# One layer stack on one Trainium2 core: the first loads asked for in another order, the residual in two parts

## The chip, the cores and the metric

The kernel runs on one core of one Trainium2 chip. The metric is the device time of one execution in microseconds; the median of three runs of the kernel before is 2234.72 us (2231.57 to 2235.82). TensorE is written PE in the profile, VectorE DVE, ScalarE ACT, GpSimd POOL, SyncE SP.

## What is computed

Eight layers one after another on x of shape (16, 256, 256), each with a layer norm ahead of it and a residual add behind it. Only the first matters here. With xn = layernorm(x), ctx of shape (16, 77, 256):

```
Sim   = (xn @ w1)[:, :, None] + (ctx @ w2)[:, None, :] + (xn * w3) @ ctx^T + b_sim
A     = softmax(Sim, axis=2);  hq_hat = A @ ctx
Batt  = softmax(max(Sim, axis=2), axis=1);  hc_bar = Batt @ xn
x     = x + concat([xn, hq_hat, xn * hq_hat, xn * hc_bar]) @ W_qv + b_qv
x     = x + bit_ffn(layernorm(x))          # second layer, then six more
```

## The kernel before

Everything lives in on-chip memory from start to end: the residual `c.x` (tile `x_resid`, 32 tiles of 128 rows by 256, 4 MB), the transposed context `c.ctx_t` (1232 KB), two weight buffers `w_att` and `w_ffn`. `program` (L2847 on) calls `setup`, then one function per layer. Each of these is a block in which the five engines run their own instruction lists, tied by semaphores; at the end of a block all engines meet, so no engine begins the next block before all have left the last.

`setup` (L2703 on): SP asks for `ctx_t` (L2725), the whole `x` (L2726), the mask (L2727) and nine small constants (L2729 to L2735) and then waits until all of them are there (L2736, L2737). POOL and DVE build identity, masks and ones beside it (L2742 to L2768).

Stage one is `bidaf` (L145 on, tiles named `L0x_...`). Its SP list asks for `w_sim`, `b_sim`, `b_qv` (L195 to L197), calls `prefetch` and then asks for the context by tokens, `hq_tok` (L199, 77 partitions by 16 batches by 256). `prefetch` (in `program`) for stage one asks for `W_qv` (`load_bidaf`, L2804), then for the next stage's two weights (`load_bit`, L2811 and L2813, tile `w_ffn`), and **waits for both**, so L199 stands behind these waits.

Its compute: PE forms rows `ctx @ w2` (L209), ACT forms `keys` (L402) and `key_row` (L407) and then waits for `hq_tok` before it goes into its batch loop, DVE splits the bias (L317 to L321) and waits for `W_qv`. Then come 16 batches of two tiles, two batches ahead: layer norm on DVE (L810 to L845), four PE transposes (L853), copy `hc` on ACT (L445), scores (L224, L225), softmax, `hq_hat` (L253), and the output matmuls (L272, L277, L282, L283), whose sum DVE adds to the residual (L394). `batches` unrolls the first four steps and the last two and loops over the rest. `second(b)` means that an operation has a predecessor whose buffer it must wait for. In the code before, the three lines that order SP's part of stage one are

```python
            prefetch(sp)
            sp.dma_start(hq_tok[:, :, :], c.io["ctx"].rearrange("b s d -> s b d")).then_inc(hq_loaded, 16)
            sp.wait_ge(small_loaded, 48)
```

Of the kernel before, what the change touches and what calls it, by code (L numbers as in the profile page):

```python
# [27 lines left out]
P = 128  # L28
B, S, D = 16, 256, 256
# [10 lines left out]
def upto(b, per, k=None):  # L40

    return b * per + (per if k is None else k)
# [7 lines left out]
def exists(b):  # L50
    return not isinstance(b, int) or 0 <= b < B
# [16 lines left out]
def batches(eng, step, lead, tail=0):  # L68


    last = B - 2
    for b in range(-lead, 2):
        step(b, b % 2)
    with eng.Fori(1, last // 2) as j:
        for par in range(2):
            step(j * 2 + par, par)
    for b in range(last, B + tail):
        step(b, b % 2)
# [66 lines left out]
def bidaf(core, name, prefetch):  # L145
# [5 lines left out]
    nc, c = core.nc, core  # L151
# [4 lines left out]
    with ExitStack() as ctx:  # L156
        def sb(n, shape, dt=F32):
            return core.sb(f"{name}_{n}", shape, dt, ctx)

        def sem(n):  # L160
            return core.sem(f"{name}_{n}", ctx)
# [5 lines left out]
        hq_tok = sb("hq_tok", [S2, B, D])  # L167
# [12 lines left out]
        small_loaded, hq_loaded = sem("small_loaded"), sem("hq_loaded")  # L180
# [12 lines left out]
        @block.sync  # L193
        def _(sp):
            sp.dma_start(w_sim[:, :, :], c.io["w_sim"]).then_inc(small_loaded, 16)  # L195
            sp.dma_start(b_sim[:, :], c.io["b_sim"]).then_inc(small_loaded, 16)
            sp.dma_start(b_qv[:, :], c.io["b_qv"]).then_inc(small_loaded, 16)  # L197
            prefetch(sp)
            sp.dma_start(hq_tok[:, :, :], c.io["ctx"].rearrange("b s d -> s b d")).then_inc(hq_loaded, 16)  # L199
            sp.wait_ge(small_loaded, 48)  # L200
            sp.wait_ge(hq_loaded, 16)

        @block.tensor
        def _(pe):
            pe.wait_ge(small_loaded, 48)
            for i in range(NCOL):
                n0, n1 = i * CW, min((i + 1) * CW, B * S2)
                for k in range(KC):
                    last = pe.matmul(c.ps[0:1, i, 0:n1 - n0], w_sim[:, 1, k:k + 1], c.ctx_t[:, k, n0:n1],  # L209
                                     start=k == 0, stop=k == KC - 1)  # L210
                last.then_inc(rows_banked, 1)
# [103 lines left out]
        def _(v):  # L315
# [60 lines left out]
            def step(b, p):  # L376
                f, q, g = b + 1, 1 - p, b + 2
                if exists(g):
                    norm.dve_stats(v, g, p)
                if exists(f):  # L380
                    least(f)
                    scale_att(f, q)
                if exists(g):
                    norm.dve_xn(v, g, p, lambda e: e.wait_ge(norm.turned, upto(g - 2, 1)))
                if exists(f):
                    scale_row(f)
                    mean_hc(f, q)
                    products(f, q)
                if exists(g):
                    max_scores(g, p)  # L390
                if exists(b):
                    v.wait_ge(y_banked, upto(b, 1))
                    rows = c.x[:, bass.ds(b * TB, TB), :]
                    v.tensor_tensor(rows, rows, c.ps[:, Y_BANK, :].rearrange("p (t d) -> p t d", t=TB), ALU.add).then_inc(x_done, 1)  # L394

            batches(v, step, 2)

        @block.scalar
        def _(a):
            a.wait_ge(small_loaded, 48)  # L400
            for k in range(KC):
                a.activation(keys[:, k, :], c.ctx_t[:, k, :], ACT.Identity, scale=w_sim[:, 2, k:k + 1],  # L402
                             bias=w_sim[:, 0, k:k + 1]).then_inc(keys_done, 1)
# [2296 lines left out]
ATT = {"L1": ("W_Q", "W_K", "W_V", "W_O"), "L2": ("Wq", "Wk", "Wv", "Wo"), "L3": ("Wq", "Wk", "Wv", "Wo")}  # L2700


def setup(core):  # L2703

    nc, c, io = core.nc, core, core.io
    ctx = core.ctx
# [9 lines left out]
    c.gate_b = c.sb("gate_b", [P, 8], F32)  # L2716
    c.expert_b = c.sb("expert_b", [P, 8, D // P], F32)
    c.small_loaded = c.sem("small_loaded")
    c.x_loaded = c.sem("x_loaded")
    consts = c.consts  # L2720
    R13 = S2 - 64
    with nc.Block() as block:
        @block.sync
        def _(sp):
            sp.dma_start(c.ctx_t[:, :, :], io["ctx_t"].rearrange("(k p) n -> p k n", p=P)).then_inc(c.small_loaded, 16)  # L2725
            sp.dma_start(c.x[:, :, :], io["x"].rearrange("(t p) d -> p t d", p=P)).then_inc(c.x_loaded, 16)  # L2726
            sp.dma_start(c.mask_i[:, :, :], io["mask"].rearrange("(t p) s -> p t s", p=P)).then_inc(c.small_loaded, 16)  # L2727
            for n in ATT:
                sp.dma_start(c.att_bias_col[n][:, :, :], io[f"{n}_bias_col"]).then_inc(c.small_loaded, 16)  # L2729
            sp.dma_start(c.conv_w[:, :, :], io["conv_w"]).then_inc(c.small_loaded, 16)  # L2730
            sp.dma_start(c.conv_b[:, :], io["conv_b"]).then_inc(c.small_loaded, 16)
            sp.dma_start(c.gate_b[:, :], io["gate_b"].broadcast_to([P, 8])).then_inc(c.small_loaded, 16)
            sp.dma_start(c.expert_b[:, :, :], io["expert_b"]).then_inc(c.small_loaded, 16)
            sp.dma_start(c.gate_w[:, :, :], io["gate_w"].rearrange("(k p) e -> p k e", p=P)).then_inc(c.small_loaded, 16)
            sp.dma_start(c.router[:, :, :], io["router"].rearrange("(k p) e -> p k e", p=P)).then_inc(c.small_loaded, 16)  # L2735
            sp.wait_ge(c.x_loaded, 16)  # L2736
            sp.wait_ge(c.small_loaded, 11 * 16)  # L2737

        @block.gpsimd
        def _(g):  # L2740
# [58 lines left out]
        sp.dma_start(rows, core.zero_rows[:, :].unsqueeze(1).broadcast_to([P, n, D])).then_inc(core.slots_clear, 16)  # L2799


def load_bidaf(core, sp):

    sp.dma_start(core.w_att[:, :].rearrange("p (f n) -> p f n", n=D),  # L2804
                 core.io["W_qv"].rearrange("(f p) n -> p f n", p=P)).then_inc(core.loaded["L0x"][0], 16)
# [41 lines left out]
def program(nc, io, only=None):  # L2847
    with ExitStack() as ctx:
        core = Core(nc, ctx, io)
        layers = [layer for layer in LAYERS if only is None or layer[0] in only]  # L2850
        for name, _, _, raises in layers:
            core.loaded[name] = (core.sem(f"{name}_weights_loaded"), raises)
        setup(core)
        for i, (name, layer, load, _) in enumerate(layers):
            def prefetch(sp, i=i):

                if i == 0:
                    load(core, sp)
                if i + 1 < len(layers):
                    layers[i + 1][2](core, sp)  # L2860
                if layers[i][0] == "L0f" or only is not None:
                    clear_slots(core, sp)
                sp.wait_ge(*core.loaded[layers[0][0]])
                if i + 1 < len(layers):
                    sp.wait_ge(*core.loaded[layers[i + 1][0]])
            layer(core, name, prefetch)
            core.clear_sems()
# [48 lines left out]
```

## Time and profile before

| | |
|---|---|
| median of three runs | 2234.72 us |
| profiled execution | 2238.58 us, of it 2236.9 us span |
| granted TensorE clock, mean | 0.922 |
| PE, DVE busy | 1777.7 us (79%), 1662.1 us (74%) |
| all engines enter stage one | 21.6 us |
| first score matmul | 42.98 us |
| first residual add of stage one | 70.33 us |
| last matmul of stage one ends | about 229 us |

Times in the trace count from the first instruction. The granted clock is 1.00 at TensorE's upper level (2.4 GHz) and 0.50 at its lower (1.2 GHz). A row's bracket says how long the engine had been idle before it and what ended that.

### The profile page before, as it was taken

To read this page: it belongs to the slowest core of one execution; us is meant where nothing else is said; L and a number is where in the kernel's file an instruction comes from. 1 tells how busy PE (TensorE), PEld (TensorE's weight loads), DVE (VectorE), ACT (ScalarE), POOL (GpSimd) and SP (SyncE) were. 2 spreads that over 40 slices of the span, in tenths; PEclk is the share of its full clock that TensorE was granted. 3 is DMA by queue.
4 is the path that set the end of the run, shared out by engine and by line. 5 is a ranking of instruction groups with operands and counts; after the bars stand their busy time and mean duration, and the time that the engine had idled before them with its cause. 6 is when DMAs were issued, how large, how long until landed. Compare 5 with 4: busy or idle time off the path is not lost. (4 is left out here: it accounts for less than half of the span.)

```text
span 2236.9 us, 41531 instructions
## 1 busy us (share of the span) xinstructions
PE 1777.7 (79%) x12330; PEld 1475.5 (66%) x12330; DVE 1662.1 (74%) x3870; ACT 1137.8 (51%) x2912; POOL 973.9 (44%) x1161
## 2 busy tenths in 40 slices
PE   3999466666988879798588778288888688888999
PEld 1777466664666669798455555178777566658998
DVE  1555799984899958654688887567776699977776
ACT  1333377773666644365355555233333466655555
POOL 0000132322566547400477775567776356642221
PEclk8999789996999989999799999589999899998999
DMA  5000990002000012254210000000000100000000
GB/s 179 1 0 0 322 331 0 0 0 71 1 0 0 0 48 74 94 180 147 67 29 29 28 28 10 19 1 0 0 0 0 38 1 0 0 0 11 19 23 24
DMA packets 90075, 99.40 MB, mean 44 GB/s; under 512 B 6177, under 2 KB 85109, under 8 KB 89973
## 3 DMA queue, kind: packets, MB, share of 16 engines
q1 hardware_dynamic: 83829, 81.38, 11.0%
q0 software_dynamic: 6144, 16.79, 2.4%
q8 instruction: 49, 0.80, 0.1%
q14 instruction: 53, 0.43, 0.1%
HBM read 39.95 MB, written 58.20 MB: 44 GB/s over the span
## 5 line engine op out<-in xcount | busy, mean ns | idle before, releaser
L1379 POOL TENSOR_TENSOR L_prob<-L_raw,L_inv 128x512 f32<-128x512 f32 x192 | 206.1, 1073 | 232.9 <-DVE L_inv L1177 232.4
L1293 ACT ACTIVATE L_pt<-ps 128x512 f32<-128x512 f32 x192 | 114.7, 597 | 149.8 <-PE ps L1014 145.5
L1160 DVE TENSOR_REDUCE L_neg_max<-ps 128x8 f32<-128x616 f32 x192 | 152.4, 794 | 46.7 <-PE ps L998 46.2
L84 PE MATMUL ps<-L3f_xt_hi,L3f_w_hi 128*128 128x256 f32 x512 | 149.4, 292 | 5.5 <-DVE L3f_w_lo L1436 5.5
L2218 ACT ACTIVATE L3f_act<-ps,expert_b 128x256 f32<-128x256 f32 x256 | 107.3, 470 | 91.3 <-PE ps L84 91.3
L1270 ACT ACTIVATE L_raw<-ps,L_neg_max 128x77 f32<-128x77 f32 x384 | 118.6, 337 | 55.6 <-DVE L_neg_max L1160 55.4
L84 PE MATMUL ps<-L3f_xt_lo,L3f_w_hi 128*128 128x256 f32 x512 | 145.5, 284 | 0.0
L84 PE MATMUL ps<-L3f_xt_hi,L3f_w_lo 128*128 128x256 f32 x512 | 145.4, 284 | 0.0
L1014 PE MATMUL ps<-ident,L_prob 128*128 128x128 f32 x768 | 128.8, 291 | 2.5 <-ACT L_pt L1296 2.5
L1390 POOL DMA_INDIRECT w_ffn<-slots,slot_at x64 | 64.3, 1005 | 142.6 <-POOLq L135 131.8
L768 POOL TENSOR_TENSOR L0f_hq<-L0f_h_magic,L0f_magic 128x1024 bf16<-128x1024 f32 x32 | 60.6, 1893 | 144.5 <-ACT L0f_h_magic L715 144.5
L1166 DVE TENSOR_TENSOR L_raw<-ps,L_neg_max 128x616 f32<-128x616 f32 x144 | 115.1, 799 | 7.3
L1263 ACT ACTIVATE L_raw<-L_raw 128x616 f32<-128x616 f32 x144 | 102.8, 714 | 25.1 <-DVE L_raw L1166 25.1
L1033 PE MATMUL ps<-w_att,L_rep 128*104 128x256 f32 (+1 forms) x384 | 97.2, 397 | 22.0 <-ACT L_pt L1293 22.0
L2157 DVE SCALAR_TENSOR_TENSOR L3f_acc<-L3f_act,L3f_gates,L3f_acc 128x512 f32<-128x512 f32 x112 | 84.2, 752 | 39.3 <-ACT L3f_act L2218 37.5
L1172 DVE TENSOR_REDUCE L_total<-L_raw 128x8 f32<-128x616 f32 x144 | 112.9, 784 | 0.5 <-ACT L_raw L1263 0.5
L1014 PEld LDWEIGHTS ps<-ident,L_prob 128*128 128x128 f32 x768 | 82.6, 143 | 39.2 <-issue 35.5
L84 PE MATMUL ps<-L2f_w_gu_hi,L2f_xt_hi 128*128 128x352 f32 x256 | 89.3, 349 | 21.8 <-DVE L2f_xt_lo L2492 14.1
L84 PEld LDWEIGHTS ps<-L3f_xt_hi,L3f_w_hi 128*128 128x128 f32 x512 | 98.8, 193 | 5.8 <-DVE L3f_w_lo L1436 5.8
L998 PE MATMUL ps<-L_k_diag_hi,L_qt_hi 64*128 64x308 f32 x384 | 81.8, 422 | 25.8 <-DVE L_qt_lo L1132 23.4
L84 PEld LDWEIGHTS ps<-L3f_xt_lo,L3f_w_hi 128*128 128x128 f32 x512 | 98.9, 193 | 0.0
L853 PE MATMUL ps<-ident,L_ln_xn 128*128 128x128 f32 x192 | 34.5, 307 | 80.9 <-DVE L_ln_xn L845 80.6
(395 smaller groups left out, 6471.9 us busy)
## 6 DMA issues: line engine op xcount, KB each, us to landing
slots<-zero_rows SPq DMA_DIRECT2D x6, 5760.0 KB, 35.9
w_ffn<-slots SPq DMA_DIRECT2D x39, 256.0 KB, 2.8
slots<-w_ffn SPq DMA_DIRECT2D x39, 256.0 KB, 2.2
x_resid<-in_x SPq DMA_DIRECT2D x1, 4096.0 KB, 17.2
out_x<-x_resid SPq DMA_DIRECT2D x16, 256.0 KB, 2.1
w_ffn<-in_w_t SPq DMA_DIRECT2D x2, 1024.0 KB, 8.9
w_ffn<-in_expert_w SPq DMA_DIRECT2D x2, 1024.0 KB, 6.7
ctx_t<-in_ctx_t SPq DMA_DIRECT2D x1, 1232.0 KB, 5.6
```

The lines of the kernel that those rows point to most:

```text
L84: last = pe.matmul(out, lhs[a], rhs[b], start=start and i == 0, stop=stop and i == 2)
L1014: last = pe.transpose(c.ps[:, PT_BANK + n % 2, i * P:(i + 1) * P], prob[:, n, i * P:(i + 1) * P], c.ident[:, :])
L1033: last = pe.matmul(c.ps[0:rows, PT_BANK + 1, part * D:(part + 1) * D], st[:, p, k, :], wv[:, k, :], start=k == 0, stop=k == KC - 1)
L1160: v.tensor_reduce(nm, sc, X_AXIS, ALU.max, negate=True).then_inc(maxed, 1)
L1166: v.tensor_tensor(raw[:, n, :].rearrange("p (q h s) -> p q h s", q=2, s=S2), sc, nm.unsqueeze(3).broadcast_to([P, 2, HC // 2, S2]), ALU.ad ...
L1172: v.tensor_reduce(total[:, p, n, :], raw[:, n, :].rearrange("p (h s) -> p h s", s=S2), X_AXIS, ALU.add).then_inc(summed, 1)
L1263: a.activation(raw[:, n, :], raw[:, n, :], ACT.Exp).then_inc(exped, 1)
L1270: last = a.activation(raw[:, n, h * S2:(h + 1) * S2], c.ps[:, bank, col:col + S2], ACT.Exp, bias=neg_max[:, p, n, h:h + 1], accum_out=tota ...
L1293: a.activation(pt[:, m, :, t * P:(t + 1) * P], c.ps[:, PT_BANK + n % 2, :].rearrange("p (i s) -> p i s", i=NP), ACT.Copy).then_inc(pt_done, 1)
L1379: g_.tensor_tensor(prob[:, n, 0:HC * C64].rearrange("p (h s) -> p h s", s=C64), src[:, :, 0:C64], by.broadcast_to([P, HC, C64]), ALU.mult)
L2157: v.scalar_tensor_tensor(acc[:, p, :, :], act[:, e % 4, :, :], gates[:, p, e:e + 1], acc[:, p, :, :], ALU.mult, ALU.add).then_inc(acc_done, 1)
L2218: a.activation(act[:, e % 4, o, :], c.ps[:, O_BANK + e % 4, o * S:(o + 1) * S], ACT.Gelu, bias=c.expert_b[:, e, o:o + 1]).then_inc(act_don ...
```

## The change

`setup` now asks for `ctx_t` alone, on a semaphore of its own, and waits for nothing. Stage one's SP list asks for its three small tensors, then the first four batches of x (1 MB), `W_qv`, `hq_tok`, the other twelve batches of x (3 MB), the mask and the nine small constants, then the next stage's weights through `prefetch`. SP waits for all at the list's end. PE and ACT wait for `ctx_t` at their beginning; DVE waits for the first part of x ahead of its batch loop, and for the second part after its step for b = 1, ahead of the loop whose first step begins the layer norm of batch 4.

```diff
--- before.py
+++ after.py
@@ -195,14 +195,23 @@
             sp.dma_start(w_sim[:, :, :], c.io["w_sim"]).then_inc(small_loaded, 16)
             sp.dma_start(b_sim[:, :], c.io["b_sim"]).then_inc(small_loaded, 16)
             sp.dma_start(b_qv[:, :], c.io["b_qv"]).then_inc(small_loaded, 16)
+            load_x(c, sp, 0)
+            load_bidaf(c, sp)
+            sp.dma_start(hq_tok[:, :, :], c.io["ctx"].rearrange("b s d -> s b d")).then_inc(hq_loaded, 16)
+            load_x(c, sp, 1)
+            load_small(c, sp)
             prefetch(sp)
-            sp.dma_start(hq_tok[:, :, :], c.io["ctx"].rearrange("b s d -> s b d")).then_inc(hq_loaded, 16)
             sp.wait_ge(small_loaded, 48)
             sp.wait_ge(hq_loaded, 16)
+            sp.wait_ge(c.ctx_loaded, 16)
+            for i in range(2):
+                sp.wait_ge(c.x_loaded[i], 16)
+            sp.wait_ge(c.small_loaded, 10 * 16)
 
         @block.tensor
         def _(pe):
             pe.wait_ge(small_loaded, 48)
+            pe.wait_ge(c.ctx_loaded, 16)
             for i in range(NCOL):
                 n0, n1 = i * CW, min((i + 1) * CW, B * S2)
                 for k in range(KC):
@@ -392,12 +401,16 @@
                     v.wait_ge(y_banked, upto(b, 1))
                     rows = c.x[:, bass.ds(b * TB, TB), :]
                     v.tensor_tensor(rows, rows, c.ps[:, Y_BANK, :].rearrange("p (t d) -> p t d", t=TB), ALU.add).then_inc(x_done, 1)
-
+                if isinstance(b, int) and b == 1:
+                    v.wait_ge(c.x_loaded[1], 16)
+
+            v.wait_ge(c.x_loaded[0], 16)
             batches(v, step, 2)
 
         @block.scalar
         def _(a):
             a.wait_ge(small_loaded, 48)
+            a.wait_ge(c.ctx_loaded, 16)
             for k in range(KC):
                 a.activation(keys[:, k, :], c.ctx_t[:, k, :], ACT.Identity, scale=w_sim[:, 2, k:k + 1],
                              bias=w_sim[:, 0, k:k + 1]).then_inc(keys_done, 1)
@@ -2716,25 +2729,14 @@
     c.gate_b = c.sb("gate_b", [P, 8], F32)
     c.expert_b = c.sb("expert_b", [P, 8, D // P], F32)
     c.small_loaded = c.sem("small_loaded")
-    c.x_loaded = c.sem("x_loaded")
+    c.ctx_loaded = c.sem("ctx_loaded")
+    c.x_loaded = [c.sem(f"x_loaded{i}") for i in range(2)]
     consts = c.consts
     R13 = S2 - 64
     with nc.Block() as block:
         @block.sync
         def _(sp):
-            sp.dma_start(c.ctx_t[:, :, :], io["ctx_t"].rearrange("(k p) n -> p k n", p=P)).then_inc(c.small_loaded, 16)
-            sp.dma_start(c.x[:, :, :], io["x"].rearrange("(t p) d -> p t d", p=P)).then_inc(c.x_loaded, 16)
-            sp.dma_start(c.mask_i[:, :, :], io["mask"].rearrange("(t p) s -> p t s", p=P)).then_inc(c.small_loaded, 16)
-            for n in ATT:
-                sp.dma_start(c.att_bias_col[n][:, :, :], io[f"{n}_bias_col"]).then_inc(c.small_loaded, 16)
-            sp.dma_start(c.conv_w[:, :, :], io["conv_w"]).then_inc(c.small_loaded, 16)
-            sp.dma_start(c.conv_b[:, :], io["conv_b"]).then_inc(c.small_loaded, 16)
-            sp.dma_start(c.gate_b[:, :], io["gate_b"].broadcast_to([P, 8])).then_inc(c.small_loaded, 16)
-            sp.dma_start(c.expert_b[:, :, :], io["expert_b"]).then_inc(c.small_loaded, 16)
-            sp.dma_start(c.gate_w[:, :, :], io["gate_w"].rearrange("(k p) e -> p k e", p=P)).then_inc(c.small_loaded, 16)
-            sp.dma_start(c.router[:, :, :], io["router"].rearrange("(k p) e -> p k e", p=P)).then_inc(c.small_loaded, 16)
-            sp.wait_ge(c.x_loaded, 16)
-            sp.wait_ge(c.small_loaded, 11 * 16)
+            sp.dma_start(c.ctx_t[:, :, :], io["ctx_t"].rearrange("(k p) n -> p k n", p=P)).then_inc(c.ctx_loaded, 16)
 
         @block.gpsimd
         def _(g):
@@ -2799,6 +2801,27 @@
         sp.dma_start(rows, core.zero_rows[:, :].unsqueeze(1).broadcast_to([P, n, D])).then_inc(core.slots_clear, 16)
 
 
+def load_x(core, sp, part):
+
+    rows = (slice(0, 4 * S), slice(4 * S, B * S))[part]
+    tiles = slice(rows.start // P, rows.stop // P)
+    sp.dma_start(core.x[:, tiles, :], core.io["x"][rows, :].rearrange("(t p) d -> p t d", p=P)).then_inc(core.x_loaded[part], 16)
+
+
+def load_small(core, sp):
+
+    c, io = core, core.io
+    sp.dma_start(c.mask_i[:, :, :], io["mask"].rearrange("(t p) s -> p t s", p=P)).then_inc(c.small_loaded, 16)
+    for n in ATT:
+        sp.dma_start(c.att_bias_col[n][:, :, :], io[f"{n}_bias_col"]).then_inc(c.small_loaded, 16)
+    sp.dma_start(c.conv_w[:, :, :], io["conv_w"]).then_inc(c.small_loaded, 16)
+    sp.dma_start(c.conv_b[:, :], io["conv_b"]).then_inc(c.small_loaded, 16)
+    sp.dma_start(c.gate_b[:, :], io["gate_b"].broadcast_to([P, 8])).then_inc(c.small_loaded, 16)
+    sp.dma_start(c.expert_b[:, :, :], io["expert_b"]).then_inc(c.small_loaded, 16)
+    sp.dma_start(c.gate_w[:, :, :], io["gate_w"].rearrange("(k p) e -> p k e", p=P)).then_inc(c.small_loaded, 16)
+    sp.dma_start(c.router[:, :, :], io["router"].rearrange("(k p) e -> p k e", p=P)).then_inc(c.small_loaded, 16)
+
+
 def load_bidaf(core, sp):
 
     sp.dma_start(core.w_att[:, :].rearrange("p (f n) -> p f n", n=D),
@@ -2854,8 +2877,6 @@
         for i, (name, layer, load, _) in enumerate(layers):
             def prefetch(sp, i=i):
 
-                if i == 0:
-                    load(core, sp)
                 if i + 1 < len(layers):
                     layers[i + 1][2](core, sp)
                 if layers[i][0] == "L0f" or only is not None:
```

## Rows read from the trace of the kernel before

**Rows 1.** The page: its span, and the chain that ended last, by line.
```profile
span 2236.9 us, 41531 instructions
...
PE ps L84 8%; PE ps L853 0%; PE ps L2082 0%; PE ps L2061 0%; POOL L3f_powed L2242 0%; POOL L3f_ln_rstd L823 0%; DVE L3f_ln_stats L810 0%; ACT L3f_xt_hi L2211 0%; DVE L3f_acc L2157 0%; DVE L3f_w_lo L1436 0%; DVE L3f_ln_xn L845 0%; DVE L3f_xt
```

**Rows 2.** Timeline 0 to 43 us: start, us, engine, line, out<-in [idle before <- what ended it].
```profile
0.82 0.45 SPq L2725 DMA_DIRECT2D ctx_t<-in_ctx_t  x1
...
1.82 10.63 SPq L2727 DMA_DIRECT2D mask_i<-in_mask  x1
...
4.40 0.16 DVE L2768 TENSOR_TENSOR mask_k<-mask_k 128x4 f32<-128x4 f32 x1
...
21.63 1.28 ACT L402 ACT_TABLE_LOAD   x1 [21.63 <-PEq L2722]
...
21.64 0.34 SPq L195 DMA_DIRECT2D L0x_w_sim<-in_w_sim  x1
...
22.70 0.40 SPq L2804 DMA_DIRECT2D w_att<-in_W_qv  x1
...
23.66 6.91 PE L209 MATMUL ps<-ctx_t,L0x_w_sim 128*1 128x411 f32 x12 [23.66 <-DMA L0x_b_qv<-in_b_qv]
...
27.72 0.13 PEld L209 LDWEIGHTS ps<-ctx_t,L0x_w_sim 128*1 128x1 f32 x1 [0.56 <-issue]
...
28.34 0.75 DVE L810 BATCH_NORM_STATS2 L0x_ln_stats<-x_resid 128x6 f32<-128x256 f32 x2 [3.65 <-DMA w_att<-in_W_qv]
...
29.37 0.08 PEld L209 LDWEIGHTS ps<-ctx_t,L0x_w_sim 128*1 128x1 f32 x1 [0.26 <-issue]
...
31.35 0.63 PE L853 MATMUL ps<-ident,L0x_ln_xn 128*128 128x128 f32 x4 [0.78 <-DVE L0x_ln_xn L845]
...
33.90 0.34 SPq L199 DMA_DIRECT2D L0x_hq_tok<-in_ctx  x1
...
42.33 0.60 ACT L445 ACTIVATE L0x_hc<-ps 128x512 f32<-128x512 f32 x1 [11.13 <-DMA L0x_hq_tok<-in_ctx]
```

**Rows 3.** SP's own waits up to 140 us: us in total, times, longest.
```profile
SPq L2865 <- DMA w_ffn<-in_w_t: 9.6, 1, 9.6
...
SPq L2737 <- DMA router<-in_router: 4.1, 1, 4.1
```

**Rows 4.** Windows: from:to us, busy us (count) per engine, PEclk, DMA share, GB/s.
```profile
7.00:17.00 10.00, 0.00 (x0) 0.00 (x0) 0.00 (x0) 0.00 (x0) 0.00 (x0) 1.00 1.10 350
...
24.00:25.00 1.00, 1.00 (x3) 0.15 (x2) 0.66 (x2) 1.00 (x2) 0.00 (x0) 1.00 0.62 138
...
25.00:28.00 3.00, 3.00 (x6) 0.62 (x5) 0.00 (x0) 1.95 (x3) 0.00 (x0) 1.00 1.06 375
...
35.00:36.00 1.00, 0.00 (x0) 0.00 (x0) 0.00 (x0) 0.00 (x0) 0.00 (x0) 0.89 0.63 89
...
36.00:41.00 5.00, 0.00 (x0) 0.00 (x0) 0.00 (x0) 0.00 (x0) 0.00 (x0) 0.50 0.73 222
```

**Rows 5.** DMA view up to 140 us: KB each, median us from issue to landing.
```profile
w_ffn<-in_w_t SPq DMA_DIRECT2D x2, 1024.0 KB, 8.9
...
w_att<-in_W_qv SPq DMA_DIRECT2D x1, 1024.0 KB, 5.6
```

**Rows 6.** Windows, columns as in rows 4: the clock low, then up again.
```profile
42.98:63.00 20.02, 17.31 (x53) 13.06 (x54) 8.78 (x33) 6.23 (x20) 1.40 (x2) 0.50 0.00 0
...
63.00:64.00 1.00, 1.00 (x5) 0.52 (x3) 0.00 (x0) 0.00 (x0) 0.00 (x0) 0.96 0.00 0
```

**Rows 7.** Timeline 57 to 82 us: the same matmuls at both clock levels, two residual adds.
```profile
57.90 1.91 PE L272 MATMUL ps<-w_att,L0x_hat 128*128 128x256 f32 x4
...
64.61 1.03 PE L272 MATMUL ps<-w_att,L0x_hat 128*128 128x256 f32 x4
...
81.21 0.69 DVE L394 TENSOR_TENSOR x_resid<-x_resid,ps 128x512 f32<-128x512 f32 x1 [0.86 <-PE ps L283]
```

**Rows 8.** Window behind stage one, columns as in rows 4.
```profile
230.00:2237.00 2007.00, 1598.46 (x11486) 1338.70 (x11486) 1560.36 (x3525) 1073.30 (x2730) 960.14 (x1129) 0.92 0.14 45
```

## Prediction

> **What bounds the kernel now.** I read the page's chain first. It runs through the last layer alone, matmuls of L84 at 8% of the span [rows 1], and so says nothing of the beginning: it ends where it meets an engine that is never idle. A change to the first loads has to be read from the beginning, so the next view is the timeline from 0 to 43 us [rows 2], and then SP's waits, the DMA's rate in windows, and the granted clock.
>
> The timeline shows two stalls in which nothing computes. The first: DVE ends the constants at 4.40 + 0.16 = 4.56 us, and no engine goes on until 21.6, because SP stays in the first block until the last small load has landed (its wait, 4.1 us, begins at 17.04, ends at 21.14) [rows 2, 3]. The second: PE's last transposes for batch 0 end at 31.35 + 0.63 = 31.98, and ACT copies `hc` only at 42.33, after 11.13 us of idling that the landing of `hq_tok` ended. `hq_tok` was asked for at 33.90 alone, since SP sat 9.6 us in `prefetch` waiting for the next stage's weights [rows 2, 3]. From 42.33 on there is no wait for a load in stage one. Everything behind that point is a string of stages that start when the one before has ended, so time taken away ahead of 42.33 should come off the end one for one, and that is the quantity to forecast: **when does the first `hc` copy start after the change?**
>
> **Part one, the block of constants ends early.** SP waits for nothing there. The last to finish is then DVE at 4.56. Before, 21.14 to 21.64 passed from SP's last wait to SP's first request in stage one, 0.50 us [rows 2, 3]. So stage one begins at 5.06, 16.58 earlier. Every request of SP's list up to `b_qv` moves by this: `b_qv`, after which PE starts at 23.66 before, would let it start at 7.1. The new wait on `ctx_t` could hold that up. Its request stays at 0.82; 1.26 MB at the 375 GB/s of a mixed stretch take 3.4 us, with 1.9 us until data flow (below) and 1 until the semaphore: about 7.1 as well [rows 2, 4]. I take 7.1 to 7.5. PE's rows L209 take 6.91 us, ending at about 14.3. Weight loads of these come 0.68 us apart first (one shown; the six before it stand 0.68 or 0.69 apart) and 0.34 at the end [rows 2], so PE works at its lower level (1.2 GHz) first, though the record gives 1.00. All twelve at 0.68 would be 8.2, ending at 15.7. ACT has its table load of 1.28 us at the start, and 2.7 us of `keys`; neither ends after PE's rows.
>
> **Part two, the queue.** Requests behind `b_qv`: x part one (1 MB) at 22.70 - 16.58 = 6.12, `W_qv`, `hq_tok`. From a request to data at full rate: `W_qv` is asked for at 22.70; the window 24:25 has 138 of 375 GB/s, so data flow from 24.63, 1.93 after. `hq_tok`, asked for at 33.90, has 89 of 222 in 35:36, so from 35.60, 1.70 after [rows 2, 4]. With 1.93, x part one flows from 8.05. It and `W_qv` are 2.10 MB; at 375 GB/s 5.6 us (at the 350 of x alone [rows 4] 6.0): until 13.65. `hq_tok` is 1.26 MB and is slower, 222 GB/s at a DMA share of 0.73 against 1.06 to 1.10 for the others [rows 4]: 5.7 us, until 19.3. Before, its data by the same sum ended at 41.3 and ACT started at 42.33, 1.03 later. So ACT can start at **20.4**.
>
> The compute ahead of it: DVE's layer norm needs `W_qv` (its wait stands first) and x part one. `W_qv` data ended before at 24.63 + 2.80 = 27.4 and DVE began at 28.34, 0.9 after; now 13.65 + 0.9 = 14.6. From DVE's start to the end of the transposes took 31.98 - 28.34 = 3.64 [rows 2], so 18.2; PE's rows (14.3 to 15.7) are done ahead of it. `hq_tok` stays the last to arrive, by 2.1 us, and 18.3 is the earliest start if it came at once.
>
> Gain: 42.33 - 20.4 = **21.9 us**. 2234.72 - 21.9 = 2212.8, forecast **2213**. The profiled execution, 2238.58 with its span of 2236.9, stands 3.9 above the median; by itself it would go to 2216.7.
>
> **What is moved behind.** x part two (3 MB), the mask, nine constants and the next stage's weights now follow. SP's request of the mask took 10.63 us before, standing behind 4 MB of x [rows 2]: a request isn't taken while the one before has too much to pour in. So x part two and what follows hold SP up; behind SP's queue stand only requests, no compute. x part two has 3.15 MB at 350 GB/s, 9.0 us, landing at about 19.3 + 9.0 + 1 = 29.3. DVE asks for it after the step for b = 1, whose residual add was at 81.21 [rows 7], now about 59.3: cover of 30 us. The next stage's weights (2.1 MB) land near 37, needed after 200. The mask and biases are needed later still. The constants cost no rate where anything waits. All nothing, and I know of no operation that the change adds but waits, long since met, of at most some 0.1 us.
>
> **The clock.** After the transposes the granted clock falls: 0.89 in 35:36, 0.50 behind [rows 4]; it rises only in 63:64, when PE had worked through matmuls of 256 columns since 57.90 [rows 6, 7]. After the change PE's idle stretches are 14.3 to 17.5 and 18.2 to 21.0 instead of one of 11 us. I expect the fall all the same, as only 0.63 us of transposes lie between them, and scores of 77 columns with gaps follow; then the fill up to the first 256-column matmuls runs at the lower level (1.2 GHz) as before. That is the choice of this forecast. If the upper level held: PE is busy 17.31 of 20.02 us from 42.98 to 63 [rows 6], and the same four matmuls took 1.91 us there and 1.03 at 64.61 [rows 7]: at most 17.31 x (1 - 1.03/1.91) = 8.0 us more gain. A rise that comes 4 us later than before costs at most 4 x 0.46 = 1.8.
>
> The Trainium skill (TensorE: Matmul & The Clock Gate, section HAM oscillation) says that a clock at its upper level is kept when the engine's idle gaps stay short. By that rule the gain would be larger than my sum; it is rival A. The fall in 35:36 agrees that long gaps lose it; no row of before has two gaps of about 3 us in sequence.
>
> **Rivals.**
>
> A. **The clock stays up.** For: both idle stretches are near 3 us, and a mean of 0.89 in 35:36 [rows 4] puts the fall at 35.8, 3.8 us after the last transposes ended at 31.98. Against: the thin work that follows. Gain up to 21.9 + 8.0: 2204.8. With half of it 2209. Chance 0.13.
>
> B. **x part two takes bandwidth from `hq_tok`.** If the DMA engines served both requests by turns instead of in order, `hq_tok` would run at half of 222 GB/s, 11.4 us, ACT at 26.1 and the gain 16.2: 2218.5. Against: `W_qv` landed 5.6 us after its request with two 1 MB requests right behind it [rows 5], which is 1.9 + 2.8 + 0.9 with nothing shared. For: the two weights' median was 8.9, and the low share of `hq_tok` leaves room into which x part two flows. Chance 0.11. The Trainium skill (DMA: Bandwidth & Descriptors, section Issuing engines are not separate DMA queues) says that transfers run on the same engines and interleave with each other, which would make this rival; its section on queues, rings and completion order has each engine take one ring's work in order, and the 5.6 us agree with that.
>
> C. **The gain is given back before stage one ends.** If x part two landed after DVE's arrival at 59.3, its loop would wait. It decides from a landing later than 59.3, against 29.3 by the sum; a landing at 81.2 gives all back: 2234.7. It would need the 3 MB at some 50 GB/s. Chance 0.03.
>
> D. **Slower: more of the later stages at the lower clock.** Their mean is 0.92 over 2007 us [rows 8], so about 321 us of them lie at the lower level. All of them begin 22 us earlier and may meet the clock's decisions otherwise. Each us more at the lower level costs up to 0.46 us; from 48 us more (15% of the 321) the gain is gone, and with 60 more the kernel is at 2213 + 27.6 = 2240.6. Against: three runs, which also met the clock at different points, lie within 4.3 us. Chance 0.03.
>
> **How the numbers follow.** The forecast has 0.70: 2213, its own range 2210 to 2217 (the rates of 350 and 375, `ctx_t`, 1.8 for a later rise, 2.1 for an earlier `hq_tok`). The range for 8 in 10 reaches down into A and up through B with the 2 us by which the runs scatter about their median: **2204 to 2220**. A measurement of this kernel can tell about 0.2%, 4.5 us, from no change. The forecast, A and B are all faster by more: 0.94; C is the same, 0.03; D slower, 0.03.
>
> **What would show it.** In the profile after: SP's first request of stage one at 5.1 and not 21.6; PE's L209 from 7.1 to 7.5; DVE's first layer norm at 14.6, the transposes' end at 18.2; ACT's first `hc` at 20.4 with its idle time ended by `hq_tok`; the first residual add at 48.4 instead of 70.33; no wait of DVE for x part two. The granted clock tells A from the forecast in the windows from 21 to 41, and `hq_tok`'s rate tells B. The forecast is wrong if a request of SP's is held up ahead of `hq_tok` (the queue's limit lies lower than 3 MB of waiting requests), if `ctx_t` lands far later than 7.5, or if the stages behind 230 us change in length.

## The result and the profile after

The median went from 2234.72 us to **2217.96 us** (seven runs each): ratio 0.9918, 95% interval 0.9898 to 0.9939, so 16.8 us less with the interval from 14 to 23. A second set gave 0.9907 (0.9886 to 0.9927). The profiled execution has a span of 2217.7 us against 2236.9, 19.2 less. The forecast was 2213 in a range from 2204 to 2220, so a gain of 21.9 us was forecast and 16.8 measured.

The beginning of the changed kernel, from its timeline (start us, us, engine, line, out<-in, what ended the idle time before); these rows answer to [rows 2]:

```profile
4.84 0.35 SPq L195 DMA_DIRECT2D L0x_w_sim<-in_w_sim  x1
...
5.88 0.40 SPq L2808 DMA_DIRECT2D x_resid<-in_x  x1
...
6.87 5.80 PE L218 MATMUL ps<-ctx_t,L0x_w_sim 128*1 128x411 f32 x12 [6.87 <-DMA L0x_b_qv<-in_b_qv]
...
6.95 1.03 SPq L200 DMA_DIRECT2D L0x_hq_tok<-in_ctx  x1
...
8.02 5.31 SPq L2808 DMA_DIRECT2D x_resid<-in_x  x1
...
13.37 10.96 SPq L2814 DMA_DIRECT2D mask_i<-in_mask  x1
...
14.83 0.75 DVE L823 BATCH_NORM_STATS2 L0x_ln_stats<-x_resid 128x6 f32<-128x256 f32 x2 [6.92 <-DMA w_att<-in_W_qv]
...
17.83 1.09 PE L866 MATMUL ps<-ident,L0x_ln_xn 128*128 128x128 f32 x4 [5.16 <-DVE L0x_ln_xn L858]
...
21.67 0.60 ACT L458 ACTIVATE L0x_hc<-ps 128x512 f32<-128x512 f32 x1 [8.37 <-DMA L0x_hq_tok<-in_ctx]
...
48.79 0.69 DVE L403 TENSOR_TENSOR x_resid<-x_resid,ps 128x512 f32<-128x512 f32 x1 [0.86 <-PE ps L292]
```

The first block no longer holds anybody: SP's first request of stage one stands at 4.84 instead of 21.64, PE's rows of the keys at 6.87 instead of 23.66. The first `hc` copy starts at 21.67 instead of 42.33, **20.7 us earlier** (forecast: 20.4, that is 21.9 earlier), its idle time still ended by `hq_tok`. SP's second request of x took 5.31 us and the mask's 10.96: the queue's hold-up, now behind everything that stage one's start needs. The first residual add is at 48.79 instead of 70.33, 21.5 earlier.

Windows of the changed kernel (columns as in rows 4) and, for the loads behind, its DMA view and SP's waits; they answer to [rows 4, 6] and [rows 3, 5]:

```profile
14.00:15.00 1.00, 0.00 (x0) 0.00 (x0) 0.17 (x1) 0.00 (x0) 0.00 (x0) 1.00 0.84 166
...
16.00:17.00 1.00, 0.00 (x0) 0.00 (x0) 0.17 (x2) 0.00 (x0) 0.72 (x1) 0.87 1.12 313
...
17.00:18.00 1.00, 0.17 (x1) 0.20 (x2) 0.68 (x2) 0.00 (x0) 0.00 (x0) 0.50 1.09 248
...
22.00:24.00 2.00, 1.68 (x6) 1.43 (x6) 0.00 (x0) 0.90 (x2) 0.00 (x0) 0.50 1.10 349
...
40.00:41.00 1.00, 1.00 (x6) 0.74 (x5) 0.00 (x0) 0.00 (x0) 0.00 (x0) 0.68 0.02 8
```

```profile
x_resid<-in_x SPq DMA_DIRECT2D x1, 3072.0 KB, 22.1
```

```profile
SPq L209 <- DMA w_ffn<-in_w_t: 7.2, 1, 7.2
```

Part two of x landed at 8.02 + 22.1 = 30.1, far ahead of DVE's need at 59.7 and more; the next stage's weights at 29.64 + 0.47 + 7.2 = 37.3. The granted clock falls at 16.7 (0.87 in 16:17), before the first transposes, which therefore took 1.09 us instead of 0.63, and rises at 40.6. At the window 14:15 the rate dips to 166 GB/s.

Where the gain stands along the kernel, by the same instruction in both traces:

| point | before | after | gain |
|---|---|---|---|
| first `hc` copy | 42.33 | 21.67 | 20.66 |
| first residual add | 70.33 | 48.79 | 21.54 |
| last residual add of stage one | 229.26 | 209.05 | 20.21 |
| span | 2236.9 | 2217.7 | 19.2 |

So 0.9 us came on top while the pipeline filled, 1.3 were lost inside stage one's loop, and 1.0 behind it. A second profile of the changed kernel (a run below) has the copy at 21.04, the first add at 48.75, the last at 209.00 and a span of 2214.9: 0.3 on top, again 1.3 lost in the loop, and 1.7 won behind stage one where the first had 1.0 lost. Only the 1.3 of the loop stand in both. The experiments take these up.

### The profile page after: what moved, and what is told of

Read it like the earlier page. It is cut to its first block and busy times, and to the rows that moved or that the text cites. A ratio compares the mean times of both kernels' runs of the same rounds, so it can differ in the third digit from the quotient of the medians.

```text
span 2217.7 us, 41535 instructions
## 1 busy us (share of the span) xinstructions
PE 1777.2 (80%) x12330; PEld 1476.0 (67%) x12330; DVE 1662.6 (75%) x3870; ACT 1138.7 (51%) x2912; POOL 974.6 (44%) x1161
## 6 DMA issues: line engine op xcount, KB each, us to landing
x_resid<-in_x SPq DMA_DIRECT2D x1, 3072.0 KB, 22.1
```

## Experiments

Theory: the first `hc` copy starts when the data ahead of and in `hq_tok` have flowed, and what it gains there comes off the end. The rivals: the end of the first block's waits is what counts, not the order; requests are served by turns; the clock is kept by shorter idle stretches. All times of `hc` copies and adds are from one profiled execution each.

### Each part alone

First the early start alone, in the changed kernel with the old order of requests (parts of lines are left out at `...` in all cuts of code):

```diff
-            load_x(c, sp, 0)
-            load_bidaf(c, sp)
-            sp.dma_start(hq_tok[:, :, :], ...)
-            load_x(c, sp, 1)
-            load_small(c, sp)
+            load_x(c, sp, 0)
+            load_x(c, sp, 1)
+            load_small(c, sp)
+            load_bidaf(c, sp)
             prefetch(sp)
+            sp.dma_start(hq_tok[:, :, :], ...)
```

> Part one of the change alone: the first block waits for nothing, stage one begins with the batches' data, but the requests keep the old order: x in both parts, mask and constants, W_qv, the next stage's weights with their waits, hq_tok last. Theory (the queue's sum decides): stage one's first request at 4.8 us, but hq_tok is asked for only when 4.2 MB of x, the constants, W_qv and the next weights have landed, at about 31 us, so the first hc copy starts at 39 to 40 us (before 42.33, after the change 21.67) and the gain against before is 2 to 4 us. Rival (the 16.6 us of the first block's end carry over to everything behind it): first hc copy at 25.7, gain 16 to 17.

Ratio 0.9984 (0.9972 to 0.9995), of 2240 us 3.6. Timeline of this variant:

```profile
6.84 7.09 PE L218 MATMUL ps<-ctx_t,L0x_w_sim 128*1 128x411 f32 x12 [6.84 <-DMA L0x_b_qv<-in_b_qv]
...
19.12 0.64 SPq L2827 DMA_DIRECT2D w_att<-in_W_qv  x1
...
30.76 0.34 SPq L203 DMA_DIRECT2D L0x_hq_tok<-in_ctx  x1
...
39.19 0.60 ACT L458 ACTIVATE L0x_hc<-ps 128x512 f32<-128x512 f32 x1 [24.62 <-DMA L0x_hq_tok<-in_ctx]
```

PE's rows start at 6.84 as in the changed kernel, yet the `hc` copy is only 3.1 us earlier than before. The 16.8 us by which stage one begins earlier are spent waiting: x, constants, `W_qv` and the next weights still have to flow ahead of `hq_tok`. The rival is refuted. Then early `hq_tok` alone:

```diff
             sp.dma_start(b_qv[:, :], ...)
+            load_bidaf(c, sp)
+            sp.dma_start(hq_tok[:, :, :], ...)
             prefetch(sp)
-            sp.dma_start(hq_tok[:, :, :], ...)
```

(in the kernel before; `prefetch` no longer asks for `W_qv`)

> The kernel before with one edit: hq_tok asked for directly behind W_qv, ahead of the next stage's weights and their waits; the first block still waits for all of x and the constants. Theory: W_qv's data end at 27.4, hq_tok's 5.7 later, 1.0 to the semaphore: first hc copy at 34.1 us, 8.2 earlier than before; the granted clock falls in any case, gain 7 to 10 us in all. Rival (requests on one queue are served by turns): hq_tok shares with 2 MB of weights and lands near 37, gain 5.

Ratio 0.9958 (0.9942 to 0.9975), of 2240 us 9.4, with the interval from 6 to 13.

```profile
23.04 0.52 SPq L199 DMA_DIRECT2D L0x_hq_tok<-in_ctx  x1
...
35.28 0.60 ACT L446 ACTIVATE L0x_hc<-ps 128x512 f32<-128x512 f32 x1 [4.59 <-DMA L0x_hq_tok<-in_ctx]
```

The copy is at 35.28, 7.0 us earlier than before, between the two figures, 1.2 above the theory's and 1.7 below the rival's, so this run does not decide between them. The two parts alone give 3.1 and 7.0 us at the copy, both together with x divided 20.7: they are not added up. Early `hq_tok` is worth only 7.0 us while 5.5 MB are waited for ahead of it, and an early start only 3.1 while `hq_tok` is last. What makes the sum is the order of bytes: of some 10 MB of first loads only 4.6 (context twice, x part one, `W_qv`) now stand ahead of the first copy.

### Does the second part of x slow hq_tok?

```diff
             sp.dma_start(hq_tok[:, :, :], ...)
+            sp.wait_ge(hq_loaded, 16)
             load_x(c, sp, 1)
```

> The changed kernel, but SP asks for x part two only after hq_tok has landed. It tells whether the 1.3 us by which the first hc copy came later than forecast (21.67 against 20.4) are due to x part two, which flows beside hq_tok. If so: hc copy at 20.2 to 20.6. If hq_tok is slow by itself, or the 1.03 us of its request and the dip of the rate at 14 us count: 21.4 to 21.8. In both cases x part two lands at about 31 and DVE does not wait for it. Total time as after the change within 2 us.

The copy is at 20.86; ratio 0.9900 (0.9884 to 0.9917). Taken alone this would put 0.8 us on x part two. One variant more has the same queue (the wait of DVE moved, below), and the changed kernel itself was run again:

> The changed kernel once more. Its first hc copy stood at 21.67 us in its first profile; a variant with the same queue had 20.80 and the variant with x part two held back 20.86. If the landing of hq_tok varies from execution to execution, it lies anywhere from 20.5 to 22 here; if 21.67 belongs to this kernel, within 0.2 of it. Total as before: 2214 to 2222.

First `hc` copies: x part two held back; the variant with the same queue; the changed kernel again:

```profile
20.86 0.60 ACT L459 ACTIVATE L0x_hc<-ps 128x512 f32<-128x512 f32 x1 [6.77 <-DMA L0x_hq_tok<-in_ctx]
```

```profile
20.80 0.60 ACT L458 ACTIVATE L0x_hc<-ps 128x512 f32<-128x512 f32 x1 [7.30 <-DMA L0x_hq_tok<-in_ctx]
```

```profile
21.04 0.60 ACT L458 ACTIVATE L0x_hc<-ps 128x512 f32<-128x512 f32 x1 [7.47 <-DMA L0x_hq_tok<-in_ctx]
```

With x part two right behind, the copy came at 20.80, 21.04 and 21.67: the landing varies by 0.9 us from execution to execution, and 20.86 lies inside that. An effect of x part two on `hq_tok` is not shown; what differs between these profiles is at most 0.9 us, far from the 5.7 of rival B.

### Why does hq_tok flow at 190 to 220 GB/s?

```diff
-            sp.dma_start(hq_tok[:, :, :], ...)
+            for s0, s1, hs in ((0, 64, hq_loaded), (64, S2, hq_rest)):
+                sp.dma_start(hq_tok[s0:s1, :, :], ...).then_inc(hs, 16)
```

> The changed kernel, with hq_tok asked for in two requests, token rows 0 to 63 and rows 64 to 76. Theory: a request for 77 partitions uses only part of the DMA engines (its data came at 222 GB/s at a DMA share of 0.73, against 350 to 375 at 1.06 to 1.10); with 64 and 13 rows the busiest engine has 80 KB instead of 112, so its data take about 4 us instead of 5.7 to 6.7 and the first hc copy starts at 19.5 to 20.3 us. Rival (the rate is that of 1 KB pieces to these partitions whatever the split): hc copy stays at 21.4 to 22.

```profile
22.65 0.60 ACT L461 ACTIVATE L0x_hc<-ps 128x512 f32<-128x512 f32 x1 [9.08 <-DMA L0x_hq_tok<-in_ctx]
```

The copy came **later**, at 22.65. ACT waits for both requests. The windows 14:20 of the variant with x part two held back, where `hq_tok` flows alone, and of this one:

```profile
14.00:20.00 6.00, 0.75 (x4) 0.42 (x4) 1.92 (x7) 0.09 (x1) 0.71 (x1) 0.86 0.70 188
```

```profile
14.00:20.00 6.00, 1.09 (x4) 0.71 (x4) 1.92 (x7) 0.00 (x0) 0.72 (x1) 0.78 1.15 184
```

The share of the DMA engines went from 0.70 to 1.15, the rate from 188 to 184 GB/s. In 15:19, without the beginning and the end of the transfer, it is 211 GB/s at a share of 0.75 against 189 at 1.14. So more engines were at work and moved no more bytes; the theory falls. In 19:20 and 20:21 the rate of the split transfer sinks to 145 and 98 GB/s, about when the 13 rows should flow; no run explains that. The total had the ratio 0.9913 (0.9893 to 0.9933), like that of the changed kernel. The Trainium skill (DMA: Bandwidth & Descriptors, section Why a DMA increments its semaphore by 16 and not by 1) says that a request takes the largest number of engines up to 16 that divides the outer sizes of its source and its destination; that makes 11 for 77 rows and 16 for 64. The shares agree with it, 0.75 and 1.14. The rate shows that the number of engines is not what bounds this transfer.

```diff
-  io["ctx"].rearrange("b s d -> s b d")
+  io["ctx"].rearrange("b s d -> (b s) d").rearrange("(s b) d -> s b d", b=B)
```

> The changed kernel with hq_tok read in another order: each of the 77 partitions gets 16 rows that lie together in memory instead of 16 rows 77 KB apart. The tokens are permuted, so stage one computes with other values; all work is the same. If the scattered source rows make the transfer slow (190 to 222 GB/s): hq_tok's data take about 4 us, first hc copy at 18.9 to 19.5. If the destination of 77 partitions does: 20.5 to 22 as in the changed kernel.

```profile
8.12 0.51 SPq L2808 DMA_DIRECT2D x_resid<-in_x  x1
...
20.76 0.60 ACT L458 ACTIVATE L0x_hc<-ps 128x512 f32<-128x512 f32 x1 [6.65 <-DMA L0x_hq_tok<-in_ctx]
```

The copy is at 20.76, within 0.1 us of the lowest of the changed kernel's queue: source rows lying together do not bring it earlier. One thing beside the source changed, though. SP's request of x part two took 0.51 us instead of 5.31 and stood in the queue from 8.6 us on; in 14:15 the DMA moved 308 GB/s, where the second profile of the changed kernel has 173. So `hq_tok` was not alone here, and a faster flow of it by itself is not excluded. It speaks the more against rival B: x part two was queued 4.7 us earlier, and the copy came no later. The total had 0.9925 (0.9902 to 0.9947). What is left of the causes named is the side of the destination, 77 or 64 of the 128 partitions. That was not tried, and stays open.

### Taking hq_tok off the path

```diff
-            a.wait_ge(hq_loaded, 16)          # ahead of ACT's batch loop
...
+                    if isinstance(f, int) and f == 0:
+                        a.wait_ge(hq_loaded, 16)
                     a.activation(hq[:, q, :], hq_tok[:, f, :], ...)
```

> The changed kernel; ACT waits for hq_tok only ahead of the copy of hq for batch 0, which stood 5.1 us behind the first hc copy, and not ahead of its batch loop. Theory (hq_tok is the last to arrive and nothing else holds the first hc copy): hc copy right behind the transposes, at 18.9 to 19.1 us instead of 21.67, hq copy at 24, hq_tok hidden; 2.7 us gained at the first residual add against the changed kernel. Rival: DVE's or PE's work for batch 0 becomes the bound and the residual add moves by under 1 us.

```profile
18.92 0.60 ACT L459 ACTIVATE L0x_hc<-ps 128x512 f32<-128x512 f32 x1 [5.63 <-PE ps L867]
```

The copy is at 18.92, the first add at 45.72, 3.1 us earlier than in the changed kernel; ratio to before 0.9894 (0.9877 to 0.9910). The wait stood 5 us ahead of the first reader of `hq_tok`.

```diff
             load_x(c, sp, 0)
-            load_bidaf(c, sp)
             sp.dma_start(hq_tok[:, :, :], ...)
+            load_bidaf(c, sp)
...
-            pe.wait_ge(*c.loaded[name])       # PE and DVE, ahead of their loops
+    PE: ahead of out(0); DVE: ahead of mean_hc(0); ACT as above
```

> As the run before, and hq_tok asked for ahead of W_qv, with DVE's wait for W_qv moved to its first use (the mean of batch 0) and PE's to the first output matmul. Theory: DVE's layer norm begins with x part one at about 12 us, PE's rows for the keys end at 13 to 13.9, the first hc copy at 15.9 to 16.5; W_qv lands near 20, needed at about 25.7. Against the changed kernel 5.2 to 5.8 us gained at the first residual add, about 2212 to 2213 where the changed kernel has 2218. Rival: the lower clock, which then takes in more of the start, gives part of it back (a gain under 4).

```profile
11.47 0.75 DVE L826 BATCH_NORM_STATS2 L0x_ln_stats<-x_resid 128x6 f32<-128x256 f32 x2 [3.58 <-DMA x_resid<-in_x]
...
15.21 0.60 ACT L461 ACTIVATE L0x_hc<-ps 128x512 f32<-128x512 f32 x1 [0.75 <-PE ps L869]
...
40.90 0.69 DVE L405 TENSOR_TENSOR x_resid<-x_resid,ps 128x512 f32<-128x512 f32 x1 [0.86 <-PE ps L291]
```

```profile
20.00:32.00 12.00, 10.83 (x33) 8.20 (x34) 6.76 (x25) 3.99 (x13) 0.90 (x2) 0.50 1.00 292
...
33.00:34.00 1.00, 1.00 (x7) 0.74 (x5) 0.00 (x0) 0.38 (x1) 0.00 (x0) 1.00 0.96 354
```

The copy is at 15.21 and the first add at 40.90, 7.9 us earlier than in the changed kernel, more than the 5.8 expected. The copy gave 6.5; the rest fits the clock, which is at its lower level for 13.7 us here (19.1 to 32.8) and for 23.9 in the changed kernel. Median 2211.72, ratio 0.9890 (0.9872 to 0.9909). Such ratios overlap with that of the changed kernel (0.9918 and 0.9907); the runs taken beside them tell more. The variant with only DVE's wait moved, whose queue is that of the changed kernel, had 2219.92 (2216.93 to 2221.01), the late wait of ACT 2214.50 (2213.06 to 2216.17) and all waits late 2211.72 (2208.13 to 2216.31): 5.4 and 8.2 us less, and every run of either lies below the lowest of the first.

### The granted clock

```diff
+            def dummy(n):
+                for _ in range(n):
+                    pe.matmul(c.ps[:, 7, 0:CW], c.ones_sq[:, :], c.ctx_t[:, 0, 0:CW], start=True, stop=True)
+            dummy(7)                          # behind the rows of the keys
...
+                    dummy(4)                  # behind the transposes of batch 0
```

> The changed kernel with 11 extra matmuls of 411 columns into a PSUM bank that nothing reads, 7 behind the rows of the keys and 4 behind the transposes of batch 0, where PE is idle. It tests rival A of the prediction (no long idle stretch, so the granted clock keeps its upper level). If the clock depends on these idle stretches: granted clock 1.00 up to 22 us and through the fill, first residual add up to 8 us earlier. If the thin work of the fill (77-column matmuls with gaps) loses it anyhow: 1.00 until 22 or somewhat later, then 0.50 and a rise when the 256-column matmuls come; residual add earlier by 0 to 3 us.

```profile
22.00:23.00 1.00, 0.84 (x6) 0.77 (x6) 0.00 (x0) 0.73 (x2) 0.00 (x0) 1.00 1.09 346
...
24.00:26.00 2.00, 0.91 (x4) 0.20 (x3) 1.54 (x7) 1.02 (x5) 0.05 (x1) 0.50 1.04 323
...
40.00:42.00 2.00, 2.00 (x8) 1.21 (x6) 0.00 (x0) 0.24 (x1) 0.00 (x0) 0.76 0.00 0
```

The clock stayed at 1.00 until 23.9 (16.7 in the changed kernel), through the score matmuls of batch 0, and then fell in the fill and rose at 40.9, where it rose without the extra matmuls (40.6). First add 48.19. Without the extra matmuls it stood at 48.57 to 48.79 in three profiles and at 47.44 in the run with the other source order; ratio 0.9905 (0.9889 to 0.9922). So the clock stayed up ahead of the first copy once the idle stretches there were filled, and that bought nothing that these profiles show: the fill lost it again. When it fell at 23.9, PE had been busy from 6.87 on with one idle stretch of 1.1 us (21.1 to 22.2), so no long one took it. Rival A is refuted in the form in which it stood, that short idle stretches keep the clock up through the fill.

```diff
                 if exists(f):
                     turn_max(f, q)
+                if isinstance(f, int) and f == 0:
+                    dummy(2)
...
                     turn_att(f, q)
+                    dummy(1)                  # for f == 0
```

(on the variant with all waits late)

> The variant with all waits late (first hc copy at 15.21, first residual add at 40.9, granted clock 0.50 from 19.1 to 32.8) with three extra 411-column matmuls into a PSUM bank that nothing reads, two behind the first turning of the maxima and one behind the first turning of the attention, where PE was idle for 1.55 and 0.55 us. If these idle stretches cost the clock: granted clock 1.00 throughout the fill, and the add at 36 to 39. If the 77-column work loses it anyway: a fall at 19 to 26 and the add at 39 to 41.5. The total scatters more than this tells; the profile decides.

```profile
18.00:20.00 2.00, 1.59 (x6) 0.95 (x6) 1.51 (x7) 1.02 (x5) 0.02 (x1) 0.50 1.11 349
...
20.00:23.00 3.00, 3.00 (x7) 1.52 (x6) 1.74 (x7) 0.94 (x3) 0.69 (x1) 0.50 1.10 348
...
24.00:26.00 2.00, 2.00 (x12) 1.39 (x12) 1.35 (x6) 0.62 (x2) 0.00 (x0) 1.00 1.11 345
...
38.32 0.69 DVE L414 TENSOR_TENSOR x_resid<-x_resid,ps 128x512 f32<-128x512 f32 x1 [0.86 <-PE ps L296]
```

Neither case as written: the clock fell all the same, at 16.9, ahead of the first extra matmul at 19.15, but rose at 23.7, when PE had been busy for the whole window 20:23, instead of at 32.8. The fall, which came 2.2 us earlier than without the extra matmuls, can't be their doing; that the earlier rise is rests on one profile of each. The add is at 38.32, 2.6 us ahead of the variant without, though three matmuls were added. From the first copy to the first add pass 28.0 us before the change, 27.1 after it, 25.7 with all waits late and 23.2 here; the forecast's bound for a clock that never falls was 28.0 - 8.0 = 20.0. Median **2206.47, ratio 0.9860** (0.9831 to 0.9889): the lowest median found, 31 us below the runs of before beside it, where the changed kernel had 21; its slowest run (2211.49) lies below the fastest of the changed kernel there (2212.61). Against all waits late, taken in another set, the intervals of the ratios overlap, so the total does not show what the extra matmuls alone are worth.

### The 1.3 us lost in stage one's loop

DVE's residual add and the next layer norm, at the head of the hardware loop. Before, after (two steps of one turn), in that order:

```profile
103.34 0.69 DVE L394 TENSOR_TENSOR x_resid<-x_resid,ps 128x512 f32 x1 [0.98 <-PE ps L283]
...
103.94 0.74 DVE L810 BATCH_NORM_STATS2 L0x_ln_stats<-x_resid 128x6 f32 x2
```

```profile
104.43 0.69 DVE L403 TENSOR_TENSOR x_resid<-x_resid,ps 128x512 f32 x1 [0.98 <-PE ps L292]
...
105.24 0.75 DVE L823 BATCH_NORM_STATS2 L0x_ln_stats<-x_resid 128x6 f32 x2
...
115.77 0.69 DVE L403 TENSOR_TENSOR x_resid<-x_resid,ps 128x512 f32 x1 [0.98 <-PE ps L292]
...
116.38 0.74 DVE L823 BATCH_NORM_STATS2 L0x_ln_stats<-x_resid 128x6 f32 x2
```

Before, 0.60 us pass from add to layer norm. After the change it is 0.81 in each turn's first step (1.08 at the first entry, at 81.81) and 0.61 in the other step. The first entry and four turns make 0.48 + 4 x 0.2 = 1.3 us, the whole loss. All of the loop runs at the upper clock in both profiles (1.00 from 70 to 205 us).

```diff
-                if isinstance(b, int) and b == 1:
+                if isinstance(b, int) and b == 0:
                     v.wait_ge(c.x_loaded[1], 16)
```

> The changed kernel; DVE's wait for x part two stands one step earlier, behind the step for b = 0 (at about 49 us, when x part two has been there for 19), so that no wait stands directly ahead of the hardware loop. In the changed kernel the first layer norm of each loop turn follows the residual add by 0.81 us (1.08 at the first turn), before the change by 0.60, which is about 1.7 us in stage one over its turns. If the wait ahead of the loop causes it: 0.60 again in all turns. If the place of the code in memory or anything else does: 0.8 remains.

0.78 to 0.81 in the turns, 1.09 at the first; ratio 0.9917 (0.9901 to 0.9934). The wait's place is not the cause. The change puts two waits more into DVE's list ahead of the hardware loop. The kernel before with one wait more:

```diff
+            v.wait_ge(c.x_loaded, 16)         # L0x, ahead of DVE's batch loop
             batches(v, step, 2)
```

> The kernel before, with one wait of DVE added ahead of its batch loop (on the residual, there long since). It makes DVE's list one instruction longer ahead of the hardware loop, as the change does. If the place of the loop's code in memory causes the 0.81 us from the residual add to the next layer norm in every other step of the loop (0.60 before): 0.81 here as well, 1.08 at the first turn, and stage one longer by about 1.7 us. If it is something else of the change: 0.60 in all turns. First hc copy at 42.3 in both cases.

```profile
125.89 0.69 DVE L394 TENSOR_TENSOR x_resid<-x_resid,ps 128x512 f32 x1 [0.98 <-PE ps L283]
...
126.70 0.43 DVE L811 BATCH_NORM_STATS2 L0x_ln_stats<-x_resid 128x6 f32 x1
```

0.81 and 1.09 here too, with the old loads and the first copy at 42.20. In the run with early `hq_tok` alone, where DVE's list is the old one, it is 0.60 to 0.61 in all turns. From first to last add of stage one: 158.9 us before, 160.3 after the change, 230.50 - 70.26 = 160.2 here. One instruction more ahead of DVE's loop costs these 1.3 us, and two cost no more. That it is the place of the loop's code in memory fits, but no run moved the code without adding an instruction, so the way it works stays open. In the total it can't be told from the scatter (ratio 1.0006, 0.9991 to 1.0021).

## Why the forecast held, and where its terms were off

**The number.** 2217.96 lies in the range from 2204 to 2220, 1 us above the forecast's own range of 2210 to 2217, and nearer to rival B's 2218.5 than to 2213. The median alone would speak for B; the trace speaks against it, with the copy at 20.8 to 21.7 and not at 26.1. That B's figure fits is chance.

**The path.** Right: the first `hc` copy carried the gain, with `hq_tok` as the last to arrive. The run with the first part alone shows that this was the point to read, and not the 16.6 us of the earlier block, which by itself brings 3.1.

**Part one.** SP's first request at 4.84 (forecast 5.06): the meeting of the engines took 0.28 us, not 0.50, as DVE's last instruction and not a load ended it. PE at 6.87 (7.1 to 7.5). PE's rows took 5.80 us and not 6.91, so they ended at 12.7 and not 14.3; nothing on the path hung on that.

**Part two.** DVE's layer norm at 14.83 (14.6). The transposes' end at 18.92 (18.2): they ran at the lower clock. The copy at 20.8 to 21.7 in three profiles (20.4): the term of 5.7 us for `hq_tok`'s data was taken from one execution and was 0.4 to 1.3 too small, with the dip of the rate at 14:15 ahead of it.

**What is moved behind.** Part two of x at 30.1 (29.3), the next weights at 37.3 (37), no wait of DVE. Right.

**The clock.** It fell and ran low through the fill, as chosen, but not quite for the reason given. The first idle stretch was 5.2 us (12.7 to 17.8) and not 3.2, mainly since PE's rows ended earlier, and the clock fell within it; the two stretches of about 3 us on which rival A rested never came. The first residual add came 27.1 us behind the first copy, not 28.0, since the clock rose 19.0 us behind the copy and not 20.8; in the second profile the rise came 20.1 us behind it, and the add 27.7. The Trainium skill's rule on idle gaps (TensorE: Matmul & The Clock Gate, section HAM oscillation), by which a clock is kept while the gaps stay short, agrees with the fall at 16.7, 4 us after PE's rows ended. It does not agree with the run with these stretches filled, where the clock fell at 23.9 with no idle stretch over 1.1 us ahead of it; there the measurement decides.

**One for one behind the first copy.** This step failed in one term: 1.3 us went at the head of DVE's loop, in both profiles of the changed kernel, where the forecast had counted an added wait at nothing (at most 0.1). The rest of what the first profile lost, 1.0 us behind stage one, is not the change's doing as far as the runs show. From the last add of stage one to the end the kernel before took 2007.6 us, the changed kernel 2008.7 in one profile and 2005.9 in the other. This stretch goes with the granted clock, which differs from execution to execution: of the 13 runs of the kernel before in one set, the one with a mean granted clock of 0.927 took 2231.51 us and the one with 0.917 took 2244.74. The 0.010 between them are 0.010 x 2237 / 0.5 = 45 us more at the lower level, for 13.2 us: 0.30 us for each, and 0.24 by a straight line through all 13. A median of a few runs can therefore be off by a few us; the two sets of the changed kernel gave 16.8 and 20.8 us (2237.35 - 2216.57), and the 19.2 of the first pair of profiles lie between them. Of the 5.1 us between the forecast gain and the first set's 16.8, 0.6 to 1.2 are the later copy and 1.3 the loop, 0.3 to 0.9 came back in the fill, and the rest is within this scatter.

**Rivals.** A: the clock fell at 16.7, and with the idle stretches filled it fell too, at 23.9. B: not seen; the copy lies within 0.9 us with and without x part two behind. C: not seen; part two of x landed at 30.1. D: the mean clock stayed at 0.922 in the profiles; the scatter just named goes with the clock, as D has it, but is there without the change.

## What to carry to other kernels

Look for the first instruction that waits for the last of the early loads, and count the bytes that stand ahead of it in the queue; moving a request is worth only those bytes, and an earlier start is worth little while they stay (3.1 of 16.8 us here). Put each wait in front of the first reader, not ahead of the loop: here ACT's wait alone was worth 3.1 us more at the first output, and all waits late, with `hq_tok` asked for ahead of `W_qv`, 7.9. When the pipeline fills at the lower clock, a few matmuls in PE's idle spots may bring the rise forward by more than they cost (2.6 us here, in one profile), but check that the fill, not only the start, is covered.

## What was unexpected

- One instruction more ahead of a hardware loop on DVE lengthened each turn by 0.20 us and the first entry by 0.48, with the rest of the kernel the same.
- `hq_tok` (1.26 MB to 77 partitions) flowed at 211 GB/s with a DMA share of 0.75, and at 189 with 1.14 when asked for in 64 and 13 rows: busy engines were no sign of bytes moved.
- SP's request of x part two was held for 5.31 us with 3.3 MB asked for ahead of it, and one of 1.26 MB for 1.03; in the kernel before, 4 MB of x were taken in 0.46 us and only the next request was held. The bytes ahead don't decide it alone: with the same 3.3 MB ahead, but `hq_tok` read from rows that lie together, the request of x part two took 0.51 us.
- The clock fell at 23.9 us in the run with extra matmuls ahead of the first copy, though PE had been idle for no more than 1.1 us at a time since 6.87.
